# Row statistics by VectorE's statistics operations, the queries' rotation in PSUM, and the global tokens in quarters of the array

### What is the reference?

```python
q = _rope((x @ Wq + bq).reshape(b, l, H, Hd).transpose(0, 2, 1, 3), sin, cos)
k = _rope((x @ Wk + bk).reshape(b, l, G, Hd).transpose(0, 2, 1, 3), sin, cos)
v = (x @ Wv + bv).reshape(b, l, G, Hd).transpose(0, 2, 1, 3)
mask = (abs(i - j) <= 256) | isg[:, None] | isg[None, :]
probs = softmax(einsum('bhld,bhsd->bhls', q, k) / sqrt(64) + where(mask, 0, -inf))
x = layernorm(x + einsum('bhls,bhsd->bhld', probs, v) @ Wo + bo)
logits = x @ gate_w.T
w, sel = top_k(logits, 2); w = softmax(w)
x = layernorm(x + sum over the 2 chosen experts of w * (x @ expert_w[sel].T))
# layernorm: (x - mean) / sqrt(var + 1e-5) over a row
```

### Which lines change?

- The sums and squares for mean and variance (accumulators of the residual add, a Square pass on ScalarE) become two statistics operations over half a row each and one that joins them, on VectorE. In the second norm's last tiles these stand ahead of the next tile's first addition.
- The rotation of chunks 1 to 3 of the queries reads and writes the PSUM buffer (four passes) where it copied to bf16 in SBUF first (five); the buffer is given back after the last pass. The factor 1/8 moves into the exponentials.
- Queries against the global keys: two groups of four pairs per chunk, 128 result rows, inside steps 5 and 8 of a chunk's eight where one group of eight stood at its end. The rows are held once for values and once for the ones, so the matmuls that add the global tokens use 64 rows by 64 columns of the array in place of 80 (the array's 128) by 64.
- The residual's bias add on GpSimd is in two halves; the mask of the global keys is made in three passes.

```diff
...
+def global_keys_at(i):
+
+    if i % 8 == 5 and i < 24:
+        return i // 8 + 1, 0
+    return (i // 8, 1) if i % 8 == 0 and i > 0 else None
...
-            e.tensor_tensor(XR[r][:], XR[r][:], BOB[:], ALU.add).then_inc(s_xb, 1)
+            for half in range(2):
+                cols = slice(512 * half, 512 * (half + 1))
+                e.tensor_tensor(XR[r][:, cols], XR[r][:, cols], BOB[:, cols], ALU.add).then_inc(s_xb, 1)
...
-            e.wait_ge(s_egm, c + 1)
+            e.wait_ge(s_egm, 2 * c + p // 4 + 1)
             if i == 0:
                 b, turn = TURN["xpv",]
                 e.wait_ge(s_wr[b], turn + 1)
+            o = 1024 * (c % 2) + 512 * (p // 4)
             for b in range(2):
                 for s in range(2):
-                    v = 128 * (2 * p + s) + 64 * (s if b == 0 else 1 - s)
-                    m = e.matmul(pv_b[b][64 * s:64 * (s + 1), 0:512], VGZ[0:80, v:v + 64],
-                                 EGM[0:80, 512 * c:512 * (c + 1)], start=False, stop=True)
+                    v = 64 * (2 * p + s)
+                    m = e.matmul(pv_b[b][64 * s:64 * (s + 1), 0:512], VGZ[64 * b:64 * (b + 1), v:v + 64],
+                                 EGM[64 * b:64 * (b + 1), o:o + 512], start=False, stop=True)
             m.then_inc(s_pv, 1)
 
-        def global_keys(c):
-            b = take(("egc", c))
-            e.wait_ge(s_q, 8 * (c + 1))
-            for p in range(8):
-                i = e.matmul(wk_b[b][0:64, 0:512], KGZ[:, 64 * p:64 * (p + 1)],
-                             QP[c][:, 512 * p:512 * (p + 1)], start=(p == 0), stop=(p == 7))
+        def global_keys(c, k):
+            b = take(("egc", c, k))
+            for p in range(4 * k, 4 * k + 4):
+                query_ready(c, p)
+                i = e.matmul(wk_b[b][:, 0:512], KGZ[:, 128 * p:128 * (p + 1)],
+                             QP[c][:, 512 * p:512 * (p + 1)], start=(p == 4 * k), stop=(p == 4 * k + 3))
             i.then_inc(s_wf[b], 1)
...
             if c < 3:
                 queries(c + 1, p)
+            if global_keys_at(i) is not None:
+                global_keys(*global_keys_at(i))
...
-            if p == 7 and c < 3:
-                global_keys(c + 1)
...
-        def squares(t):
-            st = RL_ST + 8 * (t % 2)
-            if t < 12:
-                for half in range(2):
-                    b, turn = TURN["o", t, half]
-                    e.wait_ge(s_wr[b], turn + 1)
-            else:
-                e.wait_ge(s_x1p, 2 * (t - 11))
-            e.activation(AT[:, 1024 * t:1024 * (t + 1)], XP[t % 2][:], AF.Square,
-                         accum_out=RL[:, st + 2:st + 3]).then_inc(s_sq, 1)
-
         def rstd(buf, st, n):
             e.wait_ge(s_vr, n)
-            e.activation(buf[:, st + 6:st + 7], buf[:, st + 5:st + 6], AF.Ln,
-                         bias=CF[:, C_EPS:C_EPS + 1]).then_inc(s_lnr, 1)
+            var, log = buf[:, st + ST_VAR:st + ST_VAR + 1], buf[:, st + ST_LN:st + ST_LN + 1]
+            e.activation(log, var, AF.Ln, bias=CF[:, C_EPS:C_EPS + 1]).then_inc(s_lnr, 1)
             e.wait_ge(s_lnr, n)
-            e.activation(buf[:, st + 7:st + 8], buf[:, st + 6:st + 7], AF.Exp, scale=-0.5).then_inc(s_rstd, 1)
-
-        def raw_rows(n, key, bias, scale):
+            e.activation(buf[:, st + ST_RSTD:st + ST_RSTD + 1], log, AF.Exp, scale=-0.5).then_inc(s_rstd, 1)
...
-        def squares2(t):
-            e.wait_ge(s_z, t + 1)
-            e.activation(sq_p[:], sums_of(t), AF.Square,
-                         accum_out=RF[:, R_ST + 8 * (t % 3) + 2:R_ST + 8 * (t % 3) + 3]).then_inc(s_z2, 1)
...
-            e.tensor_scalar(RS[:, 0:512], wk_b[b][:], CF[:, C_BQ + p:C_BQ + p + 1], 0.125,
-                            ALU.add, ALU.mult).then_inc(s_wr[b], 1)
-            e.wait_ge(s_wr[b], turn + 1)
-            rope(QP[c][:, 512 * p:512 * (p + 1)], RS[:, 0:512], c, p).then_inc(s_q, 1)
+            dst, raw = QP[c][:, 512 * p:512 * (p + 1)], wk_b[b][:]
+            step(e.scalar_tensor_tensor(dst, raw, CF[:, C_BQ + p:C_BQ + p + 1], RT[:, 1024 * c:1024 * c + 512],
+                                        ALU.add, ALU.mult))
+            e.wait_ge(s_v, cv.n)
+            step(e.stream_shuffle(raw, raw, SHUF_MASK))
+            e.wait_ge(s_v, cv.n)
+            step(e.scalar_tensor_tensor(raw, raw, CF[:, C_BS + p:C_BS + p + 1],
+                                        RT[:, 1024 * c + 512:1024 * (c + 1)], ALU.add, ALU.mult))
+            e.wait_ge(s_v, cv.n)
+            e.tensor_tensor(dst, raw, dst, ALU.add).then_inc(s_wr[b], 1)
...
-        step(e.tensor_scalar(ZR[:, :], ZR[:, :], CF[0:80, C_GP:C_GP + 1], None, ALU.subtract))
-        e.wait_ge(s_v, cv.n)
-        step(e.tensor_scalar(GCM[:, :], ZR[0:64, :], float(WIN), None, ALU.is_gt))
-        step(e.tensor_scalar(EGM[64:80, :], ZR[64:80, :], 0.0, MS[64:80, 285:286], ALU.is_equal, ALU.mult))
-        e.wait_ge(s_v, cv.n)
-        step(e.scalar_tensor_tensor(GCM[:, :], ZR[0:64, :], float(-WIN), GCM[:, :], ALU.is_lt, ALU.add))
-        e.wait_ge(s_v, cv.n)
-        step(e.tensor_scalar(GCM[:, :], GCM[:, :], MS[0:64, 285:286], None, ALU.mult))
+        step(e.tensor_scalar(ZR[:, :], ZR[:, :], CF[:, C_GP:C_GP + 1], None, ALU.subtract))
+        e.wait_ge(s_v, cv.n)
+
+        step(e.scalar_tensor_tensor(ZR[:, :], ZR[:, :], CF[:, C_SG:C_SG + 1], ZR[:, :], ALU.mult, ALU.mult))
+        e.wait_ge(s_v, cv.n)
+        step(e.tensor_scalar(GCM[:, :], ZR[:, :], CF[:, C_TH:C_TH + 1], MS[:, 285:286], ALU.is_gt, ALU.mult))
...
         def half_sum(t, half, src):
-            st = RL_ST + 8 * (t % 2)
-            if half == 0:
-                e.wait_ge(s_xb, t + 1)
+            e.wait_ge(s_xb, 2 * t + half + 1)
             cols = slice(512 * half, 512 * (half + 1))
-            return e.scalar_tensor_tensor(XP[t % 2][:, cols], src, 1.0, XR[row_buffer(t)][:, cols], ALU.mult, ALU.add,
-                                          accum_out=RL[:, st + half:st + half + 1])
-
-        def variance(buf, st, halves):
-
-            if halves:
-                step(e.tensor_scalar(buf[:, st + 3:st + 4], buf[:, st:st + 1], buf[:, st + 1:st + 2], -1.0 / D,
-                                     ALU.add, ALU.mult))
+            return e.tensor_tensor(XP[t % 2][:, cols], src, XR[row_buffer(t)][:, cols], ALU.add)
+
+        def statistics(buf, st, rows):
+
+            for half in range(2):
+                step(e.bn_stats(buf[:, st + 6 * half:st + 6 * (half + 1)], rows[:, 512 * half:512 * (half + 1)]))
+            e.wait_ge(s_v, cv.n)
+            return e.bn_aggr(buf[:, st + ST_MEAN:st + ST_VAR + 1], buf[:, st:st + 12])
+
+        def x1_variance(t):
+            if t < 12:
+                for half in range(2):
+                    b, turn = TURN["o", t, half]
+                    e.wait_ge(s_wr[b], turn + 1)
             else:
-                step(e.tensor_scalar(buf[:, st + 3:st + 4], buf[:, st:st + 1], -1.0 / D, None, ALU.mult))
-            e.wait_ge(s_v, cv.n)
-            step(e.tensor_tensor(buf[:, st + 4:st + 5], buf[:, st + 3:st + 4], buf[:, st + 3:st + 4], ALU.mult))
-            e.wait_ge(s_v, cv.n)
-            e.scalar_tensor_tensor(buf[:, st + 5:st + 6], buf[:, st + 2:st + 3], 1.0 / D,
-                                   buf[:, st + 4:st + 5], ALU.mult, ALU.subtract).then_inc(s_vr, 1)
-
-        def x1_variance(t):
-            e.wait_ge(s_sq, t + 1)
-            variance(RL, RL_ST + 8 * (t % 2), True)
+                e.wait_ge(s_x1p, 2 * (t - 11))
+            statistics(RL, RL_ST + 16 * (t % 2), XP[t % 2]).then_inc(s_vr, 1)
 
         def x1_normalise(t):
-            st = RL_ST + 8 * (t % 2)
+            st = RL_ST + 16 * (t % 2)
             e.wait_ge(s_rstd, t + 1)
-            e.tensor_scalar(AT[:, 1024 * t:1024 * (t + 1)], XP[t % 2][:], RL[:, st + 3:st + 4],
-                            RL[:, st + 7:st + 8], ALU.add, ALU.mult).then_inc(s_x1, 1)
+            e.tensor_scalar(AT[:, 1024 * t:1024 * (t + 1)], XP[t % 2][:], RL[:, st + ST_MEAN:st + ST_MEAN + 1],
+                            RL[:, st + ST_RSTD:st + ST_RSTD + 1], ALU.subtract, ALU.mult).then_inc(s_x1, 1)
...
         def second_choice(t):
-            st = R_ST + 8 * (t % 3)
             e.wait_ge(s_z1, t + 1)
             e.scalar_tensor_tensor(sums_of(t), second_rows(t), RF[:, R_W2 + t:R_W2 + t + 1],
-                                   sums_of(t), ALU.mult, ALU.add,
-                                   accum_out=RF[:, st:st + 1]).then_inc(s_z, 1)
+                                   sums_of(t), ALU.mult, ALU.add).then_inc(s_z, 1)
 
         def variance2(t):
             e.wait_ge(s_z, t + 1)
-            e.wait_ge(s_z2, t + 1)
-            variance(RF, R_ST + 8 * (t % 3), False)
+            st = R_ST + 16 * (t % 3)
+            step(statistics(RF, st, sums_of(t)))
+            e.wait_ge(s_v, cv.n)
+            e.tensor_scalar(RF[:, st:st + 1], RF[:, st + ST_MEAN:st + ST_MEAN + 1], -1.0, None,
+                            ALU.mult).then_inc(s_vr, 1)
...
```

(93 more changed lines are left out.)

78 lines of the change are left out of this document (37 added, 41 removed).

### What does the profiler show before the change?

How to read it: one execution, slowest core, us unless ns; L and a number is a source line. 1 busy time by engine, 2 the same in 40 slices (tenths; PEclk the granted TensorE clock), 3 DMA queues, 4 the chain that set the end, 5 groups by cost and what they waited for, 6 DMA issues and landing times.

```text
span 574.0 us, 10091 instructions; the slowest of 8 cores (565.1 to 574.0 us)
## 1 busy us (share of the span) xinstructions
PE 482.1 (84%) x3677; PEld 229.7 (40%) x3677; DVE 343.5 (60%) x758; ACT 310.4 (54%) x451; POOL 268.9 (47%) x273
## 2 busy tenths in 40 slices
PE   0669979998999989999999999433999999999940
PEld 0244654443444344434433344312555555555510
DVE  6197776665689874988845556792111355555562
ACT  0003317986677776777758874400222266666665
POOL 2400034667677674768746774004123355555330
PEclk9898999998999999999989999755999999999985
DMA  8699920887748582815609319956344678888674
GB/s 140 116 178 182 185 104 2 110 111 111 117 86 120 120 146 58 184 52 77 167 20 203 133 51 303 317 242 242 125 138 153 187 234 281 273 266 261 220 231 145
DMA packets 22678, 91.67 MB, mean 160 GB/s; under 512 B 3280, under 2 KB 3668, under 8 KB 20328
## 3 DMA queue, kind: packets, MB, share of 16 engines
q0 software_dynamic: 7984, 44.87, 40.5%
q1 hardware_dynamic: 12920, 39.87, 19.9%
q10 hardware_dynamic: 1728, 6.29, 3.7%
HBM read 94.45 MB, written 35.39 MB: 226 GB/s over the span
## 4 chain that ended last, share of the span: by engine, by line
PE 67%; DVE 17%; DMA 6%; ACT 5%; issue 3%; SPq 0%; POOL 0%; POOLq 0%; DVEq 0%
PE mp L973 22%; PE wb L675 10%; PE wb L742 6%; PE sp L694 6%; PE pv L708 5%; PE pv L711 3%; PE mp_t L956 3%; ACT ES L994 3%; DMA RT<-rope 3%; DVE RS L1192 3%; PE wb L731 2%; DVE QP L1189 2%; PE pv L723 2%; PE wb L668 2%; PE mp L883 2%
## 5 line engine op out<-in xcount | busy, mean ns | idle before, releaser
L589 POOL TENSOR_TENSOR ES<-ES,CB 128x256 bf16<-128x256 bf16 (+1 forms) x160 | 144.9, 920 | 137.6 <-ACT ES L994 88.9
L994 ACT ACTIVATE ES<-sp 128x1024 bf16<-128x1024 f32 (+2 forms) x160 | 143.4, 958 | 47.1 <-PE sp L694 47.0
L973 PE MATMUL mp<-EW,XGT 128*128 x624 | 142.0, 381 | 0.1
L1099 ACT CAST YB<-mp 128x1024 bf16<-128x1024 f32 x39 | 39.5, 1012 | 106.3 <-PE mp L973 101.1
L973 PEld LDWEIGHTS mp<-EW,XGT 128*128 128x128 bf16 x624 | 59.8, 98 | 65.7 <-issue 1.6
L609 POOL DMA_INDIRECT XG<-x1s,RI x39 | 37.0, 949 | 93.9 <-PE mp_t L956 53.9
L1591 DVE COPY XGT<-mp_t 128x1024 bf16<-128x1024 bf16 x39 | 27.0, 693 | 80.5 <-PE mp_t L956 74.8
L708 PE MATMUL pv<-ES,VB 128*64 128x512 bf16 (+2 forms) x448 | 68.8, 320 | 0.0
L711 PE MATMUL pv<-ES,CB 128*64 128x512 bf16 (+2 forms) x448 | 65.6, 307 | 0.0
L675 PE MATMUL wb<-XB,WQ 128*128 128x512 bf16 x256 | 60.5, 383 | 4.3 <-DVE RL L1387 3.6
L694 PE MATMUL sp<-QP,KB 64*128 64x512 bf16 (+2 forms) x448 | 55.4, 315 | 3.9 <-ACT ES L994 3.5
(11 more groups left out here) (205 smaller groups left out, 659.4 us busy)
## 6 DMA issues: line engine op xcount, KB each, us to landing
ewb<-ewt POOLq DMA_DIRECT2D x6, 2048.0 KB, 19.8
EW<-ewb SPq DMA_DIRECT2D x6, 2048.0 KB, 17.1
ys<-YB SPq DMA_DIRECT2D x39, 256.0 KB
XR<-xstd SPq DMA_DIRECT2D x16, 512.0 KB, 4.7
out<-ZA ACTq DMA_DIRECT2D x12, 512.0 KB
XB<-xfm POOLq DMA_DIRECT2D x4, 1024.0 KB, 19.8
x1s<-AT SPq DMA_DIRECT2D x16, 256.0 KB, 7.2
EW<-ewt POOLq DMA_DIRECT2D x2, 2048.0 KB, 15.7
```

Source lines behind the costliest of these rows:

```text
L589: e.tensor_tensor(v, v, m, ALU.mult).then_inc(s_mask, 1)
L973: i = e.matmul(mp[a % 2][:, 512 * half:512 * (half + 1)], XGT[a % 2][:, 128 * ci:128 * (ci + 1)], EW[:, DynSlice(v + (1024 * ci + 512 * ha ...
L994: e.activation(dst, src, AF.Exp).then_inc(s_sr[n % 2], 1)
L1099: e.copy(YB[a % 2][:], mp[a % 2][:]).then_inc(s_yr, 1)
```

### What were the times without the change?

| | before |
|---|---|
| time, median of 3 | 575.78 us (575.34 to 576.51) |
| the profiled execution | 575.86 us, its slowest core's span 574.0 us |
| spans of the cores | 565.1 to 574.0 us |
| busy: TensorE / VectorE / ScalarE / GpSimd | 482.1 / 343.5 / 310.4 / 268.9 us |
| stretch 150 to 200 us: TensorE / VectorE / ScalarE / GpSimd | 48.16 / 41.77 / 36.91 / 36.93 us of 50 |
| expert slots, 400 to 530 us: TensorE | 130.00 of 130 us |
| TensorE waits for the rotated query before the global-key scores | 5.0 us in 3 waits |
| TensorE waits for the gate logits to be read before a query | 3.6 us in 5 waits |

### What was expected?

TensorE was taken to set the pace in the attention steps, mostly waiting for VectorE, and to fill the expert slots. Gains of 12, 3, 4 and 0.8 us, near 20, less 4 for moved waits, gave 560 us, between 551 and 568.

### Did it help?

The edit saved 1.5% of the run time.

| | before | changed |
|---|---|---|
| time, median of 4 runs | 575.56 us | 567.46 us (566.15 to 567.70) |
| ratio, 95% interval | | 0.9849 (0.9825 to 0.9874) |
| slowest core's span in the profile | 574.0 us | 565.9 us |
| spans of the cores | 565.1 to 574.0 us | 557.5 to 565.9 us |

What follows compares the result with a forecast made beforehand.

Steps and rivals of the forecast that it cites:

- Stops at the ends of chunks, 12 us: Ends of three chunks: TensorE's stop and slow global-key matmuls cost 4 us each; groups inside busy steps gain 12 us.
- The longer hold of the PSUM buffer: Query's PSUM buffer held 2.8 us, not 0.75: if TensorE stopped 1.2 us in 24 steps, about 589 us; slower, chance 0.04.
- The query's wait for the gate logits, 3 us: Attention steps: query waits 3.6 us for late VectorE; four steady PSUM passes take 2.8 us against 4 to 6; gains 3.
- Global tokens in quarters, 4 us: A step's four global matmuls, four abreast rather than two, give 0.2 us a step, 6 us over 32 steps; counted as 4.
- The last row tile, 0.8 us: Last row tile: squares and three small operations (1.2 and 0.5 us) give way to two immediate passes, gaining some 0.8 us.
- Squares and statistics: VectorE: statistics cost about two passes more per tile, 1.4 us, but give back small operations and ScalarE's squares.
- The 4 us taken off for waits that move to ScalarE or GpSimd: Deduction of 4 us from the gain of near 20 us, for waits expected to move to ScalarE or GpSimd.

### Why was the prediction right in its direction and twice too large?

The kernel before took 575.56 us, the changed one 567.46, where 560 had been forecast, between 551 and 568. The main cause of the gain: TensorE is stopped less often between steps 7 and 31 of the attention, which take 194.9 us in place of 206.8. Of these 11.9 us the last chunk gives 3.8: 3.1 because no Square pass stands between score exponentials any more (with the squares put back on ScalarE the stage took 46.0 us in place of 42.9, and the kernel 570.24 us), the rest by the narrower global-token matmuls, which give 0.09 us a step. The shorter wait for the gate logits gives 3.3 in five steps, and the starts of chunks 5.2, less 1.7 for the first groups in the steps ahead of them. Against all this stand 3.7 us lost ahead of step 0 and 1.5 us in the late tiles.

- **Stops at the ends of chunks, 12 us: the step that failed.** The forecast put 4 us on the old stop of each of three chunks and took the new groups of global-key matmuls, two of four pairs each, to be free of waits and of cost. The loss was there: with the second group one step later than in the changed kernel the three steps that begin a chunk took 24.4 us in place of 37.1. What was missed is what the groups cost. In the changed kernel the three fell to 31.9 us only, 2.5 came back as the first groups (0.85 us each) in steps 5, 13 and 21, and the stretch ahead of step 0 lost 3.7: about 1 us lost in all. The groups ask for queries long rotated, as foretold, but a group is also a turn of the two PSUM buffers. At the starts of chunks 1 and 2 it pushed the projection onto the buffer of the query that VectorE had just begun to rotate: 2.24 and 2.51 us of idle, followed on two and on four of the eight cores by matmuls at the lower clock. With the second group one step later these stages took 8.5 and 8.4 us in place of 11.8 and 12.6, and the kernel 561.84 us. Ahead of step 0 the second group waits for the buffer that eight copies (3.46 us, four in 2.79 before) still read, and the next matmuls run at a granted clock of 0.51; with that group moved too the stretch took 10.4 us in place of 13.6.
- **The longer hold of the PSUM buffer.** The forecast named it as the way to be slower and dismissed it, since in the steps looked at the buffer was wanted later. That is so in 22 of the 24 steps that compute a query. The other two start a chunk, where the new group changes whose buffer the projection takes.
- **The query's wait for the gate logits, 3 us: near.** It is gone, and five steps of 9.1 us take 8.4, some 3.3 us without the narrower matmuls' part. The reason given was half right: either the rotation in PSUM or the statistics operations alone is nearly enough (with the rotation back in SBUF 0.3 us of the wait returned, with the squares back on ScalarE nothing), and only with both undone did most of the 3.6 us return (2.1 ahead of queries, 0.5 ahead of a group). Bf16 passes beside GpSimd do stretch: with the rotation back in SBUF one took 1.73 us where 0.42 is its own time. The Trainium skill, "SBUF — State Buffer", section "SBUF: two separate sides", says that VectorE and GpSimd share one pair of ports as an exclusive lock, held for the whole instruction, and that a VectorE operation with two inputs in SBUF wants it against a GpSimd operation that reads SBUF. The trace agrees in the length: two GpSimd masks of 1.30 us in sum add 1.31 us to that pass; which engine took the ports first the rows don't show. But the rotation in PSUM bought no time in the sum (566.69 us with it undone), as its longer hold cost what its steadiness gave. That was measured with the second group in step 0; no run undid the rotation with the group moved away.
- **Global tokens in quarters, 4 us: too high.** They give 0.09 us in a step, about 2.6 us in all (with the global tokens over all 128 rows again the stages from step 0 to 31 took 1.9 us longer); the change of shape takes 0.10 of the 0.19 saved.
- **The last row tile, 0.8 us: near.** The stage behind the last expert matmul went from 22.2 to 21.2 us.
- **Squares and statistics: sized as nothing, worth a net 1.5 to 3 us.** The forecast set the statistics' 1.4 us per tile against small operations and gave ScalarE's squares no price. In the last chunk TensorE has no queries to compute, and ScalarE's order of work reaches it: 3.1 us gained. In the late tiles VectorE is the serial engine, and two passes of 0.68 us and one of 0.21 per tile, where ScalarE squared beside it, cost 1.5 us.
- **The 4 us taken off for waits that move to ScalarE or GpSimd.** They did not move there: the scores' wait for ScalarE fell from 3.5 to 0.3 us, and one wait of 0.7 us for GpSimd is new. The new waits are for VectorE and are in the losses above.

That 567.46 lies inside the range, by half a microsecond, is luck: the largest term came out at about -1 us in place of 12, and the 4 us taken off, which went to no wait of the kind named, and the 3.1 us of the squares, which stood in no term, made up for part of that.

What stays open: of the 2.3 us gained between steps 23 and 24 (9.8 to 7.5) 0.8 come back with the rotation in SBUF, 1.3 with the squares undone as well and 0.1 with the global tokens over all rows; the rest no run took back. And no row tells why the clock falls behind a stop on one core and not on another.

### What carries over to other kernels?

Where work passes through a short ring of buffers, a new piece of work is a turn, and shifts the partner of every turn behind it: write the order of turns down around the insertion and ask what each takes over and how long that is held. Moving the second group of global-key matmuls by one step took the kernel from 567.46 to 561.84 us, 5.6 us and more than two thirds of the change's whole gain. An engine that is half idle on average can still stop the others, if a long pass of it stands between two short ones that they wait for; moving that pass pays in one stage and costs where the receiving engine is the serial one.

### What was unexpected of the hardware?

- Stops of one length don't have one effect on TensorE's clock. In the changed kernel all eight cores stop for 2.24 us at the start of chunk 1 and for 2.50 or 2.51 us at that of chunk 2. Behind the first the granted clock stays at 1.00 over six microseconds on six cores and is 0.72 on two; behind the second it stays at 1.00 on four and is 0.72 to 0.74 on four, where the eight matmuls of the projection take 2.3 to 3.5 us in place of 1.90. A step with the lower clock is 1.5 us longer.
- A change from matmuls of 128 rows by 64 columns to 64 by 64 costs 0.10 us between the starts of two passes (0.21 in place of 0.11); four matmuls of the smaller shape then take 0.41 us where four of the larger take 0.60.
- Two statistics operations over 128 x 512 f32 and the one that joins them take 1.57 us (681 ns each and 209 ns), the same in the first and in the second norm.
